# A recommendation tower: ten looked-up tables instead of nine, ids spread by transfers, and half-width look-ups for the first group

**Trace summary.** How to read it: one execution, slowest core, us unless ns; L and a number is a source line. 1 busy time by engine, 2 the same in 40 slices (tenths; PEclk the granted TensorE clock), 3 DMA queues, 4 the chain that set the end, 5 groups by cost and what they waited for, 6 DMA issues and landing times.

```text
span 387.9 us, 13472 instructions
## 1 busy us (share of the span) xinstructions
PE 336.5 (87%) x6164; PEld 301.7 (78%) x6164; DVE 260.1 (67%) x203; ACT 183.7 (47%) x281; POOL 270.8 (70%) x277
## 2 busy tenths in 40 slices
PE   1877886868999999999989999999999999978747
PEld 0766785757989788888988898978888888867646
DVE  5899595792867776686758876678767777614211
ACT  3453561533455455545455455545464545446314
POOL 6787777777777777777777777777777777774000
PEclk9999898696999999999999999999999999998969
DMA  7981413342222412241223321242124112331020
GB/s 193 255 204 45 132 51 111 104 155 54 54 71 84 113 49 53 71 143 49 57 65 103 89 58 49 72 143 56 49 72 140 48 54 57 101 93 42 3 89 0
DMA packets 19047, 33.28 MB, mean 86 GB/s; under 512 B 5989, under 2 KB 11857, under 8 KB 18992
## 3 DMA queue, kind: packets, MB, share of 16 engines
q0 software_dynamic: 8768, 17.88, 17.6%
q1 hardware_dynamic: 10224, 14.55, 12.7%
HBM read 28.77 MB, written 3.68 MB: 84 GB/s over the span
## 4 chain that ended last, share of the span: by engine, by line
PE 77%; DVE 6%; DMA 5%; ACT 5%; issue 4%; POOL 1%; SPq 0%; DVEq 0%
PE hot_ps L659 17%; PE mlp_ps L659 15%; PE gram_ps L689 14%; PE transpose_ps L626 8%; PE mlp_ps L695 7%; PE mlp_ps L696 6%; PE mlp_ps L697 5%; PE hot_ids_ps L635 3%; DVE one_hot L523 2%; DMA rows<-table,ids_sb 2%; PE mlp_ps L732 2%; DVE units L512 2%; POOL rows L372 1%; DMA scratch<-w 1%; ACT embed_t L445 1%
## 5 line engine op out<-in xcount | busy, mean ns | idle before, releaser
L372 POOL DMA_INDIRECT rows<-table,ids_sb x272 | 269.9, 992 | 83.5 <-issue 81.0
L523 DVE TENSOR_TENSOR one_hot<-hot_ids_ps,row_numbers_sb 125x2048 fp32r<-125x2048 f32 x72 | 165.1, 2296 | 69.5 <-PE hot_ids_ps L635 66.7
L659 PE MATMUL hot_ps<-one_hot,table_hi 125*128 125x256 f32 x320 | 85.9, 303 | 5.5 <-DVE table_lo L534 4.1
L659 PE MATMUL hot_ps<-one_hot,table_lo 125*128 125x256 f32 x320 | 82.3, 292 | 0.0
L659 PE MATMUL mlp_ps<-one_hot,table_hi 125*128 125x256 f32 x256 | 66.5, 296 | 4.6 <-issue 3.2
L659 PEld LDWEIGHTS hot_ps<-one_hot,table_hi 125*128 125x128 f32 x320 | 64.6, 202 | 7.4 <-issue 7.4
L659 PEld LDWEIGHTS hot_ps<-one_hot,table_lo 125*128 125x128 f32 x320 | 64.8, 202 | 0.0
L659 PE MATMUL mlp_ps<-one_hot,table_lo 125*128 125x256 f32 x256 | 64.3, 288 | 0.0
L689 PE MATMUL gram_ps<-embed_t 128*27 128x27 f32 x4096 | 54.6, 195 | 9.3 <-issue 2.2
L689 PEld LDWEIGHTS gram_ps<-embed_t 128*27 128x27 f32 x4096 | 45.6, 106 | 21.2 <-issue 15.7
L390 ACT COPY embed_t<-transpose_ps 128x512 f32<-128x512 f32 (+1 forms) x48 | 54.8, 1142 | 3.0 <-PE transpose_ps L626 2.4
(11 more groups left out here) (70 smaller groups left out, 394.3 us busy)
## 6 DMA issues: line engine op xcount, KB each, us to landing
rows<-table,ids_sb POOLq DMA_INDIRECT x272
embed_t<-table SPq DMA_DIRECT2D x8, 448.0 KB
bounce<-units SPq DMA_DIRECT2D x8, 448.0 KB, 2.7
scratch<-bounce SPq DMA_DIRECT2D x7, 378.0 KB
dense_sb<-dense_t SPq DMA_DIRECT2D x8, 128.0 KB
scratch<-w SPq DMA_DIRECT2D x1, 512.0 KB, 5.6
scratch<-w_units SPq DMA_DIRECT2D x2, 252.0 KB
scratch<-table SPq DMA_DIRECT2D x1, 448.0 KB
```

The lines of the kernel that those rows point to most:

```text
L372: nc.gpsimd.indirect_dma_start(rows[:, t2, f - 1, :], None, tables[table], bass.IndirectOffsetOnAxis(ids_sb[:, tile, table:table + 1], 0)) ...
L523: nc.vector.tensor_tensor(one_hot[:, k % RING], ids.to_broadcast([HOT_P, HOT_STEPS, GROUP]), row_numbers_sb[:, :, None].to_broadcast([HOT_ ...
L659: last = nc.tensor.matmul(hot_bank(n), table[:, n, step, :], one_hot[:, k % RING, step, :], start=(step == 0 and table is table_hi), stop= ...
```

**Old kernel.**

| What | Value |
|---|---|
| three runs | 392.74 us median, 391.59 to 393.23 |
| the profiled execution's own time | 389.85 us |
| its span in the trace | 387.9 us |
| TensorE matmul busy | 336.5 us (87%) |
| VectorE busy | 260.1 us (67%) |
| ScalarE busy | 183.7 us (47%) |
| GpSimd busy | 270.8 us (70%), 272 gathers |
| granted TensorE clock, mean | 0.96 of full speed |

**Computes.**

```python
e = stack([tbl_f[ids[:, f]] for f in range(26)], axis=1)       # (2048, 26, 128)
combined = concatenate([dense[:, None, :], e], axis=1)           # (2048, 27, 128)
inter = einsum('bnd,bmd->bnm', combined, combined)[:, TRIU_I, TRIU_J]   # 351 pairs
h = concatenate([dense, inter, dense], axis=1)                   # 607
h = maximum(h @ W_top1 + b_top1, 0)                              # 512
h = maximum(h @ W_top2 + b_top2, 0)                              # 256
y = h @ W_top3                                                   # 1
```

**Patch.** HOT goes from 9 to 10, so 16 tables are gathered and four banks of four are transposed. The ids of the hot tables are no longer spread by a matmul: GpSimd's queue first copies them as 16-bit floats to DRAM (`short_ids`), and SyncE's queue spreads them from there over 125 partitions, four, four and two tables at a time, into two places in SBUF (and one borrowed place for the first group). The bank that held the spread ids now holds the row numbers. For the first group each table is looked up twice with 128 columns, tile by tile (steps A ahead of the group, B in its first half), and all ten look-ups of the second group are made in the first group's second half. To make room, units, dense features and y have one buffer instead of two, one chunk of the hidden layer shares its place with the layers' input, and one piece of the weights waits for another's place.

```diff
-HOT = 9
+HOT = 10
+PARTS = [range(0, 4), range(4, 8), range(8, 10)]
+EVENTS = HOT * (GROUPS + 1)
 STEPS = [
-    "G0 S0 Q0 H0 M0 Q1 Q2 H1 G1 W0 Q3 H2 W1 M1 Q4 M2 W2 H3 W3 M3 D0".split(),
-    "G0 Q0 H4 W4 M4 E0 Q1 Q2 H5 W5 G1 Q3 H6 M5 Q4 H7 H8 M6".split(),
+    "G0 S0 Q0 H0 M0 Q1 H1 G1 W0 Q2 H2 W1 M1 Q3 M2 W2 H3 W3 M3 H4 D0".split(),
+    "G0 Q0 H5 W4 M4 Q1 H6 W5 G1 Q2 H7 M5 Q3 H8 E0 H9 M6".split(),
 ]
-FIRST_STEPS = "H0 Q0 H1 Q1 H2 H3 Q2 H4 H5 Q3 H6 H7 Q4 E0 H8".split()
+FIRST_STEPS = "A0 Q0 A1 A2 Q1 A3 A4 Q2 A5 A6 Q3 E0 A7 A8 A9".split()
+FIRST_GROUP_STEPS = [
+    "G0 B0 Q0 B1 B2 G1 W0 B3 Q1 B4 B5 W1 Q2 B6 B7 W2 Q3 B8 B9 W3 D0".split(),
+    "G0 Q0 H0 W4 H1 Q1 H2 W5 G1 H3 Q2 H4 H5 Q3 E0 H6 H7 H8 H9".split(),
+]
...
+        def looked_up(e):
+            return (0, e % HOT, e // HOT, P) if e < TILES * HOT else (e // HOT - 1, e % HOT, 0, GROUP)
...
+            def load_hot_ids(g, part):
+                tables_of = PARTS[part]
+                s = ids_place(g, part)
+                if s is not None and s >= 2:
+                    before = (0, s - 2) if s < 4 else divmod(s - 1, len(PARTS))
+                    sp.wait_ge(one_hot_ready, event(before[0], PARTS[before[1]][-1]) + 1)
+                of_group = short_ids[g:g + 1, tables_of[0] * GROUP:(tables_of[-1] + 1) * GROUP]
+                sp.dma_start(ids_home(g, part).rearrange("p k b -> p (k b)"),
+                             of_group.to_broadcast([HOT_P, len(tables_of) * GROUP])).then_inc(
+                                 first_ids_loaded if s is None else hot_ids_loaded[s % 2], 16)
...
             load_hot_table(0)
             load_hot_table(1)
+            sp.wait_ge(ids_shortened, 16)
+            load_hot_ids(0, 0)
+            load_hot_ids(0, 1)
+            load_hot_ids(0, 2)
...
+                if c == 2:
+                    sp.wait_ge(weights_lo, 1)
                 sp.dma_start(pieces[c][0], w1_units.rearrange("(p c) h -> c p h", c=CHUNKS)[c]).then_inc(pieces_loaded, 16)
...
-            nc.gpsimd.dma_start(hot_ids_sb[:, :], hot_ids).then_inc(hot_ids_loaded, 16)
+            nc.gpsimd.dma_start(short_ids, hot_ids).then_inc(ids_shortened, 16)
...
+            def make_one_hot(e):
+                g, n, t2, width = looked_up(e)
...
+                ids = ids_home(g, part)[:, n - PARTS[part][0], None, t2 * P:t2 * P + width]
+                nc.vector.tensor_tensor(one_hot[:, e % RING, :, 0:width], ids.to_broadcast([HOT_P, HOT_STEPS, width]),
+                                        numbers_ps[0:HOT_P, 0:HOT_STEPS, None].to_broadcast([HOT_P, HOT_STEPS, width]),
                                         ALU.is_equal).then_inc(one_hot_ready, 1)
...
-                nc.tensor.matmul(hot_ids_ps[0:HOT_P, :],
-                                 selector[:, pair:pair + 1].to_broadcast([PAIR_ROWS, HOT_P]), hot_ids_sb[:, :],
-                                 start=True, stop=True).then_inc(hot_ids_ready, 1)
...
-                        last = nc.tensor.matmul(hot_bank(n), table[:, n, step, :], one_hot[:, k % RING, step, :],
+                        last = nc.tensor.matmul(hot_bank(n)[:, 0:width], table[:, n, step, :], one_hot[:, e % RING, step, 0:width],
```

More of the change, by code:

```diff
@@ L66 @@
 RING = 2
-PAIR = 2
-PAIR_ROWS = HOT * GROUPS // PAIR
+PARTS = [range(0, 4), range(4, 8), range(8, 10)]
+EVENTS = HOT * (GROUPS + 1)
+PART_PLACES = 4
 HALF = N // 2
@@ L94, with dlrm_tower @@
 STEPS = [
-    "G0 S0 Q0 H0 M0 Q1 Q2 H1 G1 W0 Q3 H2 W1 M1 Q4 M2 W2 H3 W3 M3 D0".split(),
-    "G0 Q0 H4 W4 M4 E0 Q1 Q2 H5 W5 G1 Q3 H6 M5 Q4 H7 H8 M6".split(),
+    "G0 S0 Q0 H0 M0 Q1 H1 G1 W0 Q2 H2 W1 M1 Q3 M2 W2 H3 W3 M3 H4 D0".split(),
+    "G0 Q0 H5 W4 M4 Q1 H6 W5 G1 Q2 H7 M5 Q3 H8 E0 H9 M6".split(),
 ]
 LAST_STEPS = [
-    "G0 S0 Q0 M0 Q1 G1 M1 M2 Q2 M3 D0 Q3 Q4".split(),
+    "G0 S0 Q0 M0 Q1 G1 M1 M2 Q2 M3 D0 Q3".split(),
     "G0 M4 G1 M5 M6".split(),
 ]
-FIRST_STEPS = "H0 Q0 H1 Q1 H2 H3 Q2 H4 H5 Q3 H6 H7 Q4 E0 H8".split()
-def dlrm_tower(nc, dense_t, ids, hot_ids, row_numbers, tables, w1_dense, w1_again, w1_units, b1, w2, b2, w3, identity, late_rows, bounce, y):
+FIRST_STEPS = "A0 Q0 A1 A2 Q1 A3 A4 Q2 A5 A6 Q3 E0 A7 A8 A9".split()
[3 more added lines that the diff above has]
+]
+def dlrm_tower(nc, dense_t, ids, hot_ids, row_numbers, tables, w1_dense, w1_again, w1_units, b1, w2, b2, w3, identity, late_rows, bounce, short_ids, y):
     ctx = ExitStack()
@@ L130, in dlrm_tower @@
         b2_sb = sb("b2_sb", [P, H2_CHUNKS], F32)
-        ids_sb = sb("ids_sb", [P, TILE_COUNT, TABLES], I32)
+        ids_sb = sb("ids_sb", [P, TILE_COUNT, GATHERED], I32)
         rows = sb("rows", [P, TILES, GATHERED, P], F32)
-        dense_sb = sb("dense_sb", [P, 2, GROUP], F32)
-        hot_ids_sb = sb("hot_ids_sb", [PAIR_ROWS, PAIR * GROUP], F16)
-        selector = sb("selector", [PAIR_ROWS, PAIR_ROWS], F16)
+        dense_sb = sb("dense_sb", [P, GROUP], F32)
+        hot_ids_sb = sb("hot_ids_sb", [HOT_P, 2, PART_PLACES, GROUP], F16)
         row_numbers_sb = sb("row_numbers_sb", [HOT_P, HOT_STEPS], F32)
@@ L140, in dlrm_tower @@
         embed_t = sb("embed_t", [P, EMBED_SLOTS, P, N], F32)
-        units = sb("units", [P, 2, UNITS, GROUP_BLOCKS], F32)
-        packed_hi = sb("packed_hi", [UNIT_P, BLOCK, CHUNKS, GROUP_BLOCKS], F32R)
-        packed_lo = sb("packed_lo", [UNIT_P, BLOCK, CHUNKS, GROUP_BLOCKS], F32R)
+        units = sb("units", [P, UNITS, GROUP_BLOCKS], F32)
+        first_input_hi = sb("first_input_hi", [P, CHUNKS * GROUP], F32R)
+        first_input_lo = sb("first_input_lo", [P, CHUNKS * GROUP], F32R)
         dense_hi = sb("dense_hi", [P, BLOCK, GROUP_BLOCKS], F32R)
         dense_lo = sb("dense_lo", [P, BLOCK, GROUP_BLOCKS], F32R)
-        hidden1_hi = sb("hidden1_hi", [P, H1_CHUNKS, GROUP], F32R)
-        hidden1_lo = sb("hidden1_lo", [P, H1_CHUNKS, GROUP], F32R)
+        hidden1_hi_sb = sb("hidden1_hi_sb", [P, H1_CHUNKS - 1, GROUP], F32R)
+        hidden1_lo_sb = sb("hidden1_lo_sb", [P, H1_CHUNKS - 1, GROUP], F32R)
         scratch = sb("scratch", [P, 4, GROUP], F32)
         hidden2_first = sb("hidden2_first", [P, GROUP], F32)
-        y_sb = sb("y_sb", [1, 2, GROUP], F32)
         def by_chunk(at):
             return at.rearrange("p (s c q) -> p s c q", s=BLOCK, c=CHUNKS)
+        packed_hi = by_chunk(first_input_hi[0:UNIT_P, :])
+        packed_lo = by_chunk(first_input_lo[0:UNIT_P, :])
+        hidden1_hi = [hidden1_hi_sb[:, c, :] for c in range(H1_CHUNKS - 1)] + [first_input_hi[:, 0:GROUP]]
+        hidden1_lo = [hidden1_lo_sb[:, c, :] for c in range(H1_CHUNKS - 1)] + [first_input_lo[:, 0:GROUP]]
         packed_raw = by_chunk(scratch[0:UNIT_P, 0:CHUNKS, :].rearrange("p c b -> p (c b)"))
@@ L161, in dlrm_tower, with ids_place, ids_home @@
         hidden2 = [hidden2_first[:, :], scratch[:, CHUNKS, :]]
+        y_row = hidden2_first[0:1, :]
+        first_ids = hidden2_first[0:HOT_P, :].bitcast(F16).rearrange("p (k b) -> p k b", b=GROUP)
+        def ids_place(g, part):
+            if g == 0 and part == len(PARTS) - 1:
+                return None
+            return len(PARTS) * g + part - (1 if g >= 1 else 0)
+        def ids_home(g, part):
+            s = ids_place(g, part)
+            return first_ids if s is None else hot_ids_sb[:, s % 2, 0:len(PARTS[part]), :]
         spare = [embed_t[0:HOT_P, slot].rearrange("p b f -> p (b f)") for slot in range(TILES, EMBED_SLOTS)]
@@ L173, in dlrm_tower @@
         gram_ps = ps("gram_ps", [P, 2, 512])
-        hot_ids_ps = ps("hot_ids_ps", [P, 512])
         hot_ps = ps("hot_ps", [P, 512])
+        numbers_ps = ps("numbers_ps", [P, 512])
         mlp_ps = ps("mlp_ps", [P, 2, 512])
@@ L188, in dlrm_tower @@
         lo_split = sem("lo_split")
-        hot_ids_loaded = sem("hot_ids_loaded")
-        selector_ready = sem("selector_ready")
-        hot_ids_ready = sem("hot_ids_ready")
+        ids_shortened = sem("ids_shortened")
+        first_ids_loaded = sem("first_ids_loaded")
+        hot_ids_loaded = [sem("even_part_loaded"), sem("odd_part_loaded")]
+        numbers_ready = sem("numbers_ready")
         one_hot_ready = sem("one_hot_ready")
@@ L215, in dlrm_tower @@
         mlp_copied = sem("mlp_copied")
-        y_stored = [sem(f"y_stored{i}") for i in range(2)]
+        y_stored = sem("y_stored")
         pieces = [(landing[c][0:UNIT_P], w1u_hi[:, c, :], w1u_lo[:, c, :]) for c in range(CHUNKS)]
@@ L236, in dense_group @@
         def dense_group(g):
-            return dense_sb[:, g % 2, :]
+            return dense_sb[:, :]
         def dense_columns(g):
@@ L246, in gram_slot, with event @@
             return gram_ps[:, i % 2, 0:ROUND_BLOCKS * N].rearrange("p (q m) -> p q m", m=N)[:, :, first:last]
+        def event(g, n):
+            return HOT * (g + 1) + n
+        def looked_up(e):
+            return (0, e % HOT, e // HOT, P) if e < TILES * HOT else (e // HOT - 1, e % HOT, 0, GROUP)
         def hot_bank(n):
@@ L269, in embed_target, with unit_slot @@
             return embed_t[:, embed_slot(g, t2), :, f[0]:f[-1] + 1].rearrange("p b n -> p n b")
```

(125 more changed lines are left out.)

22 lines of the change are left out of this document (10 added, 12 removed).

**Predicted.** TensorE was taken to bound the steady groups, VectorE the start and first group. With +2.5 us for the first group, about +1 us for six groups and perhaps 1 us back in the tail, it forecast 395 us, range 386 to 410.

**After the run.** Slower: a run takes 8.2% more time than it did.

The changed kernel takes 428.87 us (median of 10 runs, 421.19 to 440.27) against 391.4 us for the kernel before beside it (390.19 to 393.85). The ratio is 1.0816 (95% interval 1.0756 to 1.0876), slower, and outside the predicted 386 to 410 us. The ratio leaves out the changed kernel's longest runs, so it stands for about 32 us, less than the 37.5 us between the medians.

A forecast was written before the change was run, and what follows sets the result against it.

The forecast's parts named there:

- the ten half one-hots: Before the first gram: ten half one-hots, estimated 1.2 us each, replace nine full ones on VectorE, -8 us.
- a 128-column look-up: First group: should it cost more than a 256-column one, TensorE would set the pace and the time reach 410 us.
- TensorE's work, +0.2 us: Steady groups: a tenth look-up, about 2.0 us, against removed id spreadings, 1.6 us, and transposes, 0.2 us, per group.
- about +1 us in all: Six groups between first and last: TensorE's +0.2 us a group, summed.
- the matmul that spread the ids: Steady groups: 4.5 spreadings of ids removed per group, 0.36 us each, 1.6 us off TensorE.
- Ids through two transfers in a row: Start, before the first gram: ids coming through two successive transfers cost about +2.5 us.
- The second half of the first group: Ten full one-hots replace five, +11.4 us, less a 2.33 us wait: about +9 us.
- the first half: First group: ten half one-hots for four full, +3 us, less waits for spread ids and part of weight wait: about -2 us.
- the +7 us of the sum: First group after its first gram: about -2 us in the first half and about +9 us in the second.
- the removed waits for spread ids: First half of the first group: waits of 4.03 us for spread ids were to go.
- Fewer gathers: Tail: GpSimd drops to 32 gathers a group, worth perhaps 1 us.

**Why the prediction was wrong.**

**The main cause: the first group's look-ups, tile by tile with 128 columns.** With only the first four tables' ids sent ahead of the transfers that take the gram results (the units) to DRAM and back, the kernel took 416.19 us; with the first group also looked up whole, with 256 columns and in the order of the kernel before, 397.18 us. So 19 us, more than half of the loss of about 32 us, go with the first group's new order. About 11 us of it is the narrow stream itself: with the same tile-by-tile look-ups streaming 256 columns, half of them unused, the kernel took 405.02 us.

**Where the prediction failed first: it counted half look-ups on VectorE alone.** It took the ten half one-hots at an estimated 1.2 us each as 8 us gained before the first gram. The size of the one-hot was right (1.22 us). But the first gram came at 56.61 us instead of 43.14 us. The first look-up started 5.4 us later (14.71 against 9.29 us), and the other 8 us are TensorE's, which had become the slower engine: ten look-ups of 3.3 to 3.65 us each stood in its way. The prediction said that no row showed a 128-column look-up, and that the time would reach 410 us if one cost more than one of 256 columns. One did (1.91 us with 256 columns in the kernel before), and 410 us was too little for it: with the ids sent ahead the kernel still took 416.19 us. Nor did the 8 us come where TensorE was quick. With 256 columns streamed and the ids sent ahead, the stretch from the first look-up to the first gram took 32.9 us against 33.9 us before; TensorE's waits there end with VectorE's splits of the tables, one for each.

**Two things make up that price.** First, half the columns save nearly nothing: at the quick pace a look-up takes 1.74 to 1.80 us in the changed kernel, and 1.91 us with 256 columns before, so twenty half look-ups cost TensorE almost twice ten whole ones. The Trainium skill ("TensorE: Matmul & The Clock Gate", section LDWEIGHTS) gives the loading of 128 weight columns as 128 / 1.2, 107 ns. The 0.112 us between two matmuls at the quick pace lies near it; at the slow pace there are 0.214 us between them, and one weight load is recorded with 0.19 and 0.33 us, so no run shows that the loading is what sets the pace. Second, TensorE stayed at a slow pace, which is read here as the lower of its clock's two levels, 1.2 and 2.4 GHz. Matmuls of 128 columns started 0.214 us apart from 14.95 us to the first gram, and 0.112 us apart at 62 us. The granted clock that the profile prints read 1.00 throughout, so it does not show this. The reading rests on the spacing: 0.213 us is also what matmuls of 256 columns take in the kernel before from 70 to 73 us, where the printed clock is 0.50. The engine was busy 37.9 of the 41.3 us from 14.7 to 56.0 us, and still the pace did not change. With 256 columns streamed at the same places the pace rose by the second look-up. It fell again behind waits: with that edit alone in the third look-up, after 4.76 us without work, and with the first ids moved ahead of the tables in the fifth, after 4.50 us; the others up to the first gram were quick. The Trainium skill (the same page, section Part 1: The HAM clock gate) says that the throttled state is the default and that activity releases it. These runs agree only in part: the wide look-ups were quick by the second, but more than 40 us of narrow ones, with the engine nearly always busy, brought no rise, and it then came among narrow look-ups too, at 60 us here and at 73 us with the ids sent ahead. Why it came then is open.

**What the prediction did not see at all: the ids' place in a queue.** It priced the ten-table group by TensorE's work, +0.2 us, and expected about +1 us in all. The work was priced well: once the ids are sent ahead of the units' transfers, a period (from one group's last layer to the next) is 42.1 to 42.3 us against 42.0 us before. But the change put the ids of the group after next behind a store to DRAM that SyncE waits for. VectorE needs them before that group boundary, stood still for 4 to 5 us there, and the period became 44.3 us. Sending the first four tables' ids ahead brought the ratio from 1.0816 to 1.0641, and took the kernel from 415.91 to 405.02 us where the look-ups were already wide. The prediction took the matmul that spread the ids off TensorE and did not ask when the transfer in its place would be issued.

**The smaller terms.** Ids through two transfers in a row were to cost 2.5 us at the start: the first one-hot was 7 us late (12.21 against 5.25 us). Moving them ahead of the tables, 500 KB each, gained nothing (405.01 against 405.02 us), since the tables then came later and one look-up ran at the slow pace. The second half of the first group was to cost 9 us more and the first half 2 us less: with wide look-ups and ids in order, the stretch from the first gram to the first group's last layer took 96.8 us against 88.2 us, +8.6 us, near the +7 us of the sum. Where the first group is looked up whole, that stretch took 80.6 us, 7.6 us less than before. Whether the removed waits for spread ids did that is not shown: its first gram is 12 us later, so the weights had more time to arrive. Fewer gathers were to bring 1 us in the tail; it shortened by about half a microsecond.

**What remains.** With both causes undone the kernel is 1.0144 of the kernel before, about 6 us. Of the 7.0 us between the spans, 4.4 us lie ahead of the first group's last layer, 0.4 us in the five periods and 2.2 us behind them. The kernel has the tenth table to load and split, the late ids and single buffers; which of these holds how much was not separated.

**What to carry to other kernels.**

A piece of work cut in half is half as dear only on an engine whose time goes with its size: look at what each engine pays for the half before calling the start shorter. Here a matmul of 128 columns took 0.112 us where one of 256 took 0.12 us. When a value that an engine made is replaced by a transfer, follow the queue that issues it: what stands ahead of it there, when that ends, and which engine will stand still for it. And compare the spacing of equal matmuls early and late in a trace before trusting a busy share or a printed clock.

**What the runs showed that was not expected.**

Twice the columns made the look-ups quicker: after the first few, 1.9 to 2.2 us with 256 columns against 3.3 to 3.65 us with 128, at the same place in a program that differs in little else. How long the slow pace lasts varies: to about 60 us in one profile and 73 us in another with the same instructions up to there. The kernels with narrow look-ups spread from 421.19 to 440.27 us and from 414.65 to 427.37 us; those with 256 columns from 413.92 to 418.20 us, 403.57 to 405.91 us and 396.74 to 397.44 us. That the spread comes from this pace would fit, but no run here shows it.
